# Gate logits of a vision tower's expert layer made as expert rows on 32-column tiles and turned back, with the fifth hidden chunk placed ahead of the turned gates

## The chip, the cores and the metric

The kernel runs on the 8 cores of one Trainium2 chip. Each core computes two of the sixteen images and shares nothing with the others. The metric is the device time in microseconds of the slowest core.

## What is computed

The reference, cut to what matters (shapes of one core: two images of 1024 tokens, 64 channels, 8 heads, 16 experts with 128 hidden units each, two experts per token):

```python
h = patches @ W.T + b + pos_embed                 # 1024 x 64 per image
x = layernorm(h)
k, v = ln_per_head(x), ln_per_head(x)             # heads of 8 channels
h = h + (x @ (k.T @ v / N) per head) + x
x = layernorm(h)
gate_logits = x @ gate_w + gate_b                 # 1024 x 16
topk_vals, topk_idx = top_k(gate_logits, 2)
topk_w = softmax(topk_vals)
hid = relu(x @ w1 + b1)                           # all 16 experts, 2048 units
moe = sum over the two chosen experts of topk_w * (hid @ w2 + b2)
h = h + layernorm(x + moe) * gamma + beta
```

## The kernel before, in words

Tokens lie in pairs: an image's 1024 tokens are 8 blocks of 128, and two blocks (2 x 64 channels) share the 128 partitions of a turned tile. So `xs[k]`, the normalised and turned tokens of image k, is 128 x 512: rows 0 to 63 hold the channels of four even blocks, rows 64 to 127 those of four odd ones. Each of its four 128 x 128 pieces (`pair_of(j)`) is a pair of blocks.

The feed-forward part is dense over the experts. The 2048 hidden units are 16 chunks of 128 (8 units of each of the 16 experts). `hidden(k, c)` (L1075) makes chunk c of image k as two tiles, one from each half of the rows, 64 rows by 512 columns each, into two of four PSUM banks (`hid`). A tile is numbered g = 32k + 2c + n. Every tile is relued, has its bias added, and is multiplied by its gates `gt[k][n]`, 128 x 512, in one of two ways: VectorE does it in one operation out of PSUM (L805), or ScalarE relus (L502) and GpSimd multiplies (L396). GpSimd has the tiles with g % 8 in 1, 3, 5. The first eight tiles (`EARLY`) come before the gates are there, so ScalarE relus all of them into SBUF and they are gated later. `combine(k, c)` (L1110) multiplies the two gated tiles of a chunk by `w2` and adds them up in one PSUM bank: two matrices of 64 columns, one on array columns 0 to 63 and one on 64 to 127.

A bank of `hid` is free for tile g once tile g - 4 was relued or gated (`bank_free`, L1064). VectorE takes its tiles in a written order, `DVE_FIRST` = 8, 10, 0, 2, 12, 4, 14, 15, 6, 7, then the rest in rising order. GpSimd takes 1, 3, 5, 9, 11, 13 and so on. ScalarE may be four of GpSimd's relued tiles ahead (`RRING`).

The gates come from the logits. `gate_logits(k)` (L1040) takes each of the four 128 x 128 pieces of `xs` as stationary matrix and streams `gate_w`, 128 x 32 (block diagonal, so that both blocks of a pair come out at once), into `logit_bank[k]`: tokens on partitions, 8 x 16 logits in a row. `top_values(k)` on VectorE (L739) adds the gate bias into SBUF, takes the eight highest of each block (L746), and the gap of the first two. GpSimd turns the gap into the softmax (L374, L376), VectorE finds the indices (L761), marks the experts, weighs them and spreads the gates to the 128 units of a chunk (L785, two halves). TensorE turns them (`turn_gates(k, n)`, L1052: four transposes each), and they are copied to `gt`.

Everything on every engine is in an order written out by hand; each engine runs its own list and waits on semaphores. TensorE's list for the first image around the change is: gate logits, hidden chunks 0 and 1, the Gram matrix of image 1, chunk 2, times_v, chunk 3, turn_gates(0, 0), times_k, turn_gates(0, 1), chunks 4 to 7, then combine 0 and 1. For the second: chunks 14 and 15 of image 0, gate_logits(1), combine 8 and 9, hidden(1, 0) and (1, 1), combine 10 to 13, turn_gates(1, 0) and (1, 1). `gram`, `times_v` and `times_k` (L986 to L1011) belong to image 1's attention.

Of the kernel before, what the change touches and what calls it, by code (L numbers as in the profile page):

```python
# [12 lines left out]
P = 128  # L13
# [5 lines left out]
C = 64  # L19
# [11 lines left out]
GROUP_CHUNKS = 2  # L31
GROUP = GROUP_CHUNKS * TILES
LAST_SLOTS = 2
PARTS = ((0, 2), (2, 3), (3, 4))
# [21 lines left out]
FIXED = EULER + T  # L56
GATE_W, B1, K_W, V_W, PER_ROW = 0, 2 * NE, 2 * NE + CHUNKS, 2 * NE + CHUNKS + 1, 2 * NE + CHUNKS + 2
GAMMA, BETA, GATE_B, VECTORS = 0, C, 2 * C, 2 * C + NE

# [20 lines left out]
def tower(nc, patches, tok_w, pos, vectors, kv_bias, per_row, w1, w2, b2, eye_in, fixed, centre, out):  # L80
    with ExitStack() as ctx:  # L81
# [7 lines left out]
        def sem(name):  # L89
# [12 lines left out]
        gam, bet = vectors_sb[:, GAMMA:GAMMA + C], vectors_sb[:, BETA:BETA + C]  # L102
        gbias = vectors_sb[:, GATE_B:GATE_B + NE]
        per_row_sb = sb("per_row_sb", [P, PER_ROW])
        gate_w = per_row_sb[:, GATE_W:GATE_W + 2 * NE]
        b1s = per_row_sb[:, B1:B1 + CHUNKS]
        k_w, v_w = per_row_sb[0:C, K_W:K_W + 1], per_row_sb[0:C, V_W:V_W + 1]
# [28 lines left out]
        std2, rstd2, shift2 = (each(x, [P, T]) for x in ("std2", "rstd2", "shift2"))  # L136
        logit, gates = (each(x, [P, T * NE]) for x in ("logit", "gates"))
        hits, gats = (each(x, [P, 2, T, NE]) for x in ("hits", "gats"))
# [55 lines left out]
        rstd2_ready, shift2_ready, xn_ready = sem("rstd2_ready"), sem("shift2_ready"), sem("xn_ready")  # L194
        x_turned, x_ready = sem("x_turned"), sem("x_ready")
        logits_done, logit_ready, top_ready, gap_ready, egap_ready, gden_ready, wt1_ready, wt2_ready = (
            sem(x) for x in ("logits_done", "logit_ready", "top_ready", "gap_ready", "egap_ready", "gden_ready",
# [228 lines left out]
        def _(act):  # L426
# [124 lines left out]
            for g in range(B * STEP):  # L551
                if g < EARLY or on_pool(g):
                    relu(g)
                if g == 3:
                    copy_m(1)
                if g == 5:
                    copy_t(1)
                if g == 7:
                    copy_gates(0, 1)
                if g == 23:  # L560
                    root_again(1, 0)
                    root_again(1, 1)
# [12 lines left out]
                if g == 51:
                    scale_last(0)
# [7 lines left out]
        def _(dve):  # L584
# [150 lines left out]
            def copy_x():  # L735
                dve.wait_ge(x_turned, 2)
                nc.vector.tensor_copy(xs[0][:, half_of(1)], x_bank[0][1][:, 0:W // 2]).then_inc(x_ready, 1)

            def top_values(k):  # L739
                dve.wait_ge(logits_done, k + 1)  # L740
                dve.wait_ge(vectors_in, 16)
                nc.vector.tensor_tensor(experts(logit[k]), logit_bank[k][:, 0:T * NE].rearrange("p (t e) -> p t e", e=NE),
                                        over_blocks(gbias, NE), ALU.add).then_inc(logit_ready, 1)
                dve.wait_ge(logit_ready, k + 1)
                for t in range(T):
                    last = nc.vector.max(top[k][:, t, :], logit[k][:, t * NE:(t + 1) * NE])  # L746
                last.then_inc(top_ready, 1)
                dve.wait_ge(top_ready, k + 1)
                nc.vector.tensor_tensor(gap[k][:, :], top[k][:, :, 1], top[k][:, :, 0], ALU.subtract).then_inc(gap_ready, 1)  # L749
# [124 lines left out]
            add_deviations(1)  # L874
            invert_deviations(1)
            top_values(0)
            mark_experts(0)
# [80 lines left out]
        def _(pe):  # L958
# [82 lines left out]
            def gate_logits(k):  # L1041
# [5 lines left out]
                for j in range(TT):  # L1047
                    last = nc.tensor.matmul(logit_bank[k][:, j * 2 * NE:(j + 1) * 2 * NE], xs[k][:, pair_of(j)],  # L1048
                                            gate_w, start=True, stop=True)
                last.then_inc(logits_done, 1)  # L1050

# [137 lines left out]

            hidden(0, 0)  # L1190
            hidden(0, 1)
            gram(1)
            hidden(0, 2)
            times_v(1)
            hidden(0, 3)
            turn_gates(0, 0)
            times_k(1)
            turn_gates(0, 1)
            hidden(0, 4)
            hidden(0, 5)  # L1200
# [21 lines left out]
            gate_logits(1)  # L1222
            combine(0, 8)
            combine(0, 9)
            hidden(1, 0)
# [79 lines left out]
```

## Time and profile before

| | us |
|---|---|
| median of 3 runs | 106.14 (105.57 to 106.28) |
| profiled execution | 106.42 |
| its span, first to last instruction, slowest core | 104.6 |
| spans of the 8 cores | 102.2 to 104.6 |
| TensorE busy in the span | 96.6 (92%) |

The span is what the profile shows of one core; the device time has 1.8 us more around it. In a row of the timeline, the first number is the start in us from the span's start, the second the length; then engine, line, operation, tile written <- tiles read, and shapes. "PE" is a matmul and "PEld" the load of its stationary matrix. A matmul of this kernel's fp32 type is recorded as two passes, a transpose as one, so x8 on L1084 is four tiles. Rows of one line overlap with the next line's by the tail of the last matmul; the time a piece of work takes on TensorE is read from start to start.

### The profile page before, as it was taken

To read this page: it belongs to the slowest core of one execution; us is meant where nothing else is said; L and a number is where in the kernel's file an instruction comes from. 1 tells how busy PE (TensorE), PEld (TensorE's weight loads), DVE (VectorE), ACT (ScalarE), POOL (GpSimd) and SP (SyncE) were. 2 spreads that over 40 slices of the span, in tenths; PEclk is the share of its full clock that TensorE was granted. 3 is DMA by queue.
4 is the path that set the end of the run, shared out by engine and by line. 5 is a ranking of instruction groups with operands and counts; after the bars stand their busy time and mean duration, and the time that the engine had idled before them with its cause. 6 is when DMAs were issued, how large, how long until landed. Compare 5 with 4: busy or idle time off the path is not lost.

```text
span 104.6 us, 1663 instructions; the slowest of 8 cores (102.2 to 104.6 us)
## 1 busy us (share of the span) xinstructions
PE 96.6 (92%) x518; PEld 51.1 (49%) x518; DVE 67.0 (64%) x240; ACT 37.1 (35%) x92; POOL 49.1 (47%) x53
## 2 busy tenths in 40 slices
PE   6895999998999999999999999999999999998940
PEld 6784997887556324433245334323433233235830
DVE  0229895998884699959619895583246554438181
ACT  0502523313488623222981204222421851320440
POOL 2023407400630899999400780956913788814000
PEclk9999999999999999999999999999999999999999
DMA  1899800000000000000000000000000002000011
GB/s 26 223 212 312 288 24 3 6 0 0 0 0 0 0 6 0 0 3 0 3 0 0 0 3 6 0 0 0 0 0 0 0 0 100 6 0 0 0 44 60
DMA packets 2059, 3.47 MB, mean 33 GB/s; under 512 B 385, under 2 KB 1282, under 8 KB 1922
## 3 DMA queue, kind: packets, MB, share of 16 engines
q1 hardware_dynamic: 1474, 2.86, 9.3%
q10 hardware_dynamic: 576, 0.50, 1.8%
q8 instruction: 4, 0.07, 0.3%
q14 instruction: 5, 0.04, 0.1%
HBM read 2.84 MB, written 0.52 MB: 32 GB/s over the span
## 4 chain that ended last, share of the span: by engine, by line
PE 66%; DVE 9%; DMA 7%; issue 6%; POOL 5%; ACT 2%; POOLq 1%; SPq 1%; DVEq 0%
PE hid L1084 24%; PE py L1099 15%; PE m L1099 8%; DMA xin<-in_patches 7%; POOL hg L396 3%; PE m L971 3%; PE m L962 2%; PE m L1060 2%; PE m L1048 2%; DVE xn L731 2%; DVE h L702 2%; ACT yn L512 2%; DVE res L940 1%; POOLq L81 1%; POOL yg L384 1%
## 5 line engine op out<-in xcount | busy, mean ns | idle before, releaser
L805 DVE SCALAR_TENSOR_TENSOR hg<-hid,nb,gt 128x512 f32<-128x512 f32 x35 | 25.4, 747 | 20.5 <-PE hid L1084 11.5
L1084 PE MATMUL hid<-xs,w1f 64*128 64x512 f32 x128 | 32.9, 618 | 0.1
L396 POOL TENSOR_TENSOR hg<-rl,gt 128x512 f32<-128x512 f32 x21 | 26.4, 1275 | 13.7 <-ACT rl L502 10.7
L502 ACT ACTIVATE rl<-hid,per_row_sb 128x512 f32<-128x512 f32 x21 | 14.4, 687 | 29.9 <-PE hid L1084 26.1
L1084 PEld LDWEIGHTS hid<-xs,w1f 64*128 64x128 f32 x128 | 11.4, 185 | 17.7 <-issue 12.5
L1099 PE MATMUL py<-hg,w2f 128*64 128x512 f32 (+1 forms) x80 | 17.6, 561 | 0.4 <-POOL hg L396 0.4
L1099 PE MATMUL m<-hg,w2f 128*64 128x512 f32 (+1 forms) x80 | 14.0, 473 | 0.0
L962 PE MATMUL m<-ones 128*128 128x128 f32 x74 | 12.8, 325 | 1.0 <-POOL ones L314 1.0
L962 PEld LDWEIGHTS m<-ones 128*128 128x128 f32 x74 | 11.5, 230 | 1.5 <-POOL ones L314 1.0
L1099 PEld LDWEIGHTS py<-hg,w2f 128*64 128x64 f32 x80 | 5.0, 136 | 10.3 <-issue 7.8
L1099 PEld LDWEIGHTS m<-hg,w2f 128*64 128x64 f32 x80 | 4.8, 136 | 7.5 <-issue 7.2
L374 POOL TENSOR_TENSOR egap<-fixed_sb,gap 128x8 f32<-128x8 f32 x2 | 3.3, 1652 | 7.3 <-DVE gap L749 7.3
L502 ACT ACTIVATE hg<-hid,per_row_sb 128x512 f32<-128x512 f32 x8 | 5.0, 686 | 2.8 <-PE hid L1084 2.8
L396 POOL TENSOR_TENSOR hg<-hg,gt 128x512 f32<-128x512 f32 x3 | 3.7, 1279 | 4.6 <-ACT gt L495 4.6
L331 POOL TENSOR_TENSOR hcen<-hc,hmc 128x512 f32<-128x512 f32 x2 | 2.1, 1072 | 6.6 <-DVE hmc L648 6.6
L323 POOL TENSOR_TENSOR posb<-pos_in_sb,embed_w 128x256 f32<-128x256 f32 x2 | 1.5, 762 | 6.0 <-DMA pos_in_sb<-in_pos 6.0
L336 POOL TENSOR_TENSOR naug<-hc,rden 128x512 f32<-128x512 f32 x1 | 1.1, 1078 | 6.5 <-DVE rden L673 6.5
L971 PE MATMUL m<-embed_w,xin 128*128 128x176 f32 x8 | 2.7, 521 | 1.3 <-DMA xin<-in_patches 1.3
L799 DVE SCALAR_TENSOR_TENSOR hg<-hg,nb,m 128x512 f32<-128x512 f32 x5 | 3.5, 741 | 0.0
L495 ACT ACTIVATE gt<-m 128x512 f32<-128x512 f32 x3 | 1.7, 596 | 4.8 <-PE m L1060 4.8
L971 PE MATMUL hid<-embed_w,xin 128*128 128x176 f32 x8 | 2.7, 517 | 0.6 <-DVE embed_w L594 0.6
L590 DVE TENSOR_REDUCE embed_w<-embed_w 128x24 f32<-128x192 f32 x1 | 0.4, 353 | 4.4 <-DMA embed_w<-in_tok_w 4.4
(150 smaller groups left out, 113.4 us busy)
## 6 DMA issues: line engine op xcount, KB each, us to landing
w1f<-in_w SPq DMA_DIRECT2D x1, 1024.0 KB, 10.8
w2f<-in_w SPq DMA_DIRECT2D x1, 512.0 KB, 8.6
xin<-in_patches ACTq DMA_DIRECT2D x1, 256.0 KB, 3.9
pos_in_sb<-in_pos SPq DMA_DIRECT2D x1, 256.0 KB, 5.9
xin<-in_patches SPq DMA_DIRECT2D x1, 256.0 KB, 7.7
out<-res SPq DMA_DIRECT2D x1, 256.0 KB, 2.0
out<-res SPq DMA_DIRECT2D x2, 128.0 KB, 2.0
fixed_sb<-in_fixed ACTq DMA_DIRECT2D x1, 140.0 KB, 7.8
```

The costliest lines, as they stand in the source:

```text
L331: nc.gpsimd.tensor_tensor(heads(hcen[k]), heads(hc[k]), per_head(hmc[k]), ALU.add).then_inc(hcen_ready, 1)
L374: nc.gpsimd.tensor_tensor(egap[k][:, :], euler, gap[k][:, :], ALU.pow).then_inc(egap_ready, 1)
L396: nc.gpsimd.tensor_tensor(hg[g % HRING][:, :], relued(g)[:, :], gt[k][n][:, :], ALU.mult).then_inc(gated_pool, 1)
L502: nc.scalar.activation(relued(g)[:, :], hid[g % GROUP][:, :], ACT.Relu, bias=b1s[:, c:c + 1]).then_inc(relu_done, 1)
L512: last = nc.scalar.activation(yn[k][:, block_of(t)], m[0][:, block_of(t)], ACT.Copy, scale=rstd3[k][:, t:t + 1])
L702: last = nc.vector.scalar_tensor_tensor(h2[k][:, block_of(t)], bank[:, first:first + C], rstd1[k][:, t:t + 1], h[k][:, block_of(t)], ALU.m ...
L799: nc.vector.scalar_tensor_tensor(hg[g][:, :], hg[g][:, :], nb1[:, c:c + 1], gate_bank[0][n][:, :], ALU.add, ALU.mult).then_inc(gated_dve, 1)
L805: nc.vector.scalar_tensor_tensor(hg[g % HRING][:, :], hid[g % GROUP][:, :], nb1[:, c:c + 1], gt[k][n][:, :], ALU.max, ALU.mult).then_inc(g ...
L962: nc.tensor.matmul(bank[:, 0:P], ones[:, :], ones[:, :], start=True, stop=True)
L971: last = nc.tensor.matmul(embed_bank[k][half][:, i * PAIR:(i + 1) * PAIR], xin[k][:, pair_of(half * HALF_PAIRS + i)], embed_w[:, 0:PAIR], ...
L1084: nc.tensor.matmul(hid[(g + n) % GROUP][:, :], w1f[rows, pair_of(c)], xs[k][rows, :], start=True, stop=True).then_inc(s_done, 1)
L1099: last = nc.tensor.matmul(y[n * C:(n + 1) * C, 0:columns.stop - columns.start], w2f[:, block_of(c)], hg[(g + n) % HRING][:, columns], star ...
```

## The change

The gate logits swap roles. `gate_w` (128 x 32) is now stationary and each piece of `xs` streams, 128 columns. Each of the four matmuls writes 32 partitions of its own (`logit_bank[k][j*32:(j+1)*32, 0:128]`), that is, each stands on 32 columns of the array. The result has experts on rows, so the gate bias is one value per partition. A new operation adds it and copies the 128 x 128 result to SBUF (`take_logit_rows`): on VectorE for image 0, on ScalarE for image 1, after the relu of tile 29. A new transpose (`turn_logits`) turns it back into the same bank, and `top_values` copies it out with a plain copy in place of the addition. The turn stands on TensorE behind `hidden(0, 0)` for image 0 and behind `combine(0, 8)` for image 1.

Second, chunk 4 of image 0 moves from behind the turned gates to ahead of them, and `times_k(1)` moves from between the two turns to behind them.

The gate bias moves from the broadcast `vectors` (144 to 128 columns) to a column of `per_row` (50 to 51).

```diff
-                    last = nc.tensor.matmul(logit_bank[k][:, j * 2 * NE:(j + 1) * 2 * NE], xs[k][:, pair_of(j)],
-                                            gate_w, start=True, stop=True)
-                last.then_inc(logits_done, 1)
+                    last = nc.tensor.matmul(logit_bank[k][j * 2 * NE:(j + 1) * 2 * NE, 0:P], gate_w, xs[k][:, pair_of(j)],
+                                            start=True, stop=True, skip_group_check=True)
+                last.then_inc(rows_done, 1)
+
+            def turn_logits(k):
+                pe.wait_ge(rows_ready, k + 1)
+                nc.tensor.transpose(logit_bank[k][:, 0:P], turned_logit[k][:, :], eye).then_inc(logits_done, 1)
...
+            def take_logit_rows():
+                act.wait_ge(rows_done, 2)
+                nc.scalar.activation(turned_logit[1][:, :], logit_bank[1][:, 0:P], ACT.Identity,
+                                     bias=gate_bias).then_inc(rows_ready, 1)
...
+            def take_logit_rows():
+
+                dve.wait_ge(rows_done, 1)
+                nc.vector.tensor_scalar(turned_logit[0][:, :], logit_bank[0][:, 0:P], gate_bias, None,
+                                        ALU.add).then_inc(rows_ready, 1)
+
             def top_values(k):
                 dve.wait_ge(logits_done, k + 1)
-                dve.wait_ge(vectors_in, 16)
-                nc.vector.tensor_tensor(experts(logit[k]), logit_bank[k][:, 0:T * NE].rearrange("p (t e) -> p t e", e=NE),
-                                        over_blocks(gbias, NE), ALU.add).then_inc(logit_ready, 1)
+                nc.vector.tensor_copy(logit[k][:, :], logit_bank[k][:, 0:T * NE]).then_inc(logit_ready, 1)
...
             hidden(0, 0)
+            turn_logits(0)
             hidden(0, 1)
             gram(1)
             hidden(0, 2)
             times_v(1)
             hidden(0, 3)
+            hidden(0, 4)
             turn_gates(0, 0)
+            turn_gates(0, 1)
             times_k(1)
-            turn_gates(0, 1)
-            hidden(0, 4)
             hidden(0, 5)
...
             gate_logits(1)
             combine(0, 8)
+            turn_logits(1)
             combine(0, 9)
```

TensorE's order before, from image 0's logits (L1048) to hidden chunk 7 (L1084 is the hidden tiles, x2 to a chunk; L996 gram, L1004 times_v, L1060 the gate turns, L1009 and L1011 times_k):

```order
L1048 MATMUL m<-per_row_sb,xs 128x32 x4
L1084 MATMUL hid<-xs,w1f 128x512 x4
L996 MATMUL m<-naug 65x65 x8
L1084 MATMUL hid<-xs,w1f 128x512 x2
L1004 MATMUL m<-kvaug,maug 65x64
L1084 MATMUL hid<-xs,w1f 128x512 x2
L1060 MATMUL m<-eye_sb,spread 128x128 x4
L1009 MATMUL py<-eye_sb,fixed_sb 128x64
L1011 MATMUL py<-tm,kvaug 128x64
L1060 MATMUL m<-eye_sb,spread 128x128 x4
L1084 MATMUL hid<-xs,w1f 128x512 x8
```

The same stretch now (L1063 logits, L1103 hidden tiles, L1069 the turn of the logits, L1011 gram, L1019 times_v, L1079 the gate turns, L1024 and L1026 times_k):

```order
L1063 MATMUL m<-xs,per_row_sb 32x128 x4
L1103 MATMUL hid<-xs,w1f 128x512 x2
L1069 MATMUL m<-eye_sb,turned_logit 128x128
L1103 MATMUL hid<-xs,w1f 128x512 x2
L1011 MATMUL m<-naug 65x65 x8
L1103 MATMUL hid<-xs,w1f 128x512 x2
L1019 MATMUL m<-kvaug,maug 65x64
L1103 MATMUL hid<-xs,w1f 128x512 x4
L1079 MATMUL m<-eye_sb,spread 128x128 x8
L1024 MATMUL py<-eye_sb,fixed_sb 128x64
L1026 MATMUL py<-tm,kvaug 128x64
L1103 MATMUL hid<-xs,w1f 128x512 x6
```

The pair of chunks 0 and 1 is split by a transpose, chunk 4 joins chunk 3, the eight gate turns stand together, and three chunks are left behind them.

TensorE's order before around image 1's logits (L1099 is combine):

```order
L1084 MATMUL hid<-xs,w1f 128x512 x4
L1048 MATMUL m<-per_row_sb,xs 128x32 x4
L1099 MATMUL py<-hg,w2f 64x512 x4
L1084 MATMUL hid<-xs,w1f 128x512 x4
L1099 MATMUL py<-hg,w2f 64x512 x8
L1060 MATMUL m<-eye_sb,spread 128x128 x8
```

And now (L1118 is combine):

```order
L1103 MATMUL hid<-xs,w1f 128x512 x4
L1063 MATMUL m<-xs,per_row_sb 32x128 x4
L1118 MATMUL py<-hg,w2f 64x512 x2
L1069 MATMUL m<-eye_sb,turned_logit 128x128
L1118 MATMUL py<-hg,w2f 64x512 x2
L1103 MATMUL hid<-xs,w1f 128x512 x4
L1118 MATMUL py<-hg,w2f 64x512 x8
L1079 MATMUL m<-eye_sb,spread 128x128 x8
```

The turn splits the pair of combines; the gate turns keep their place in the list.

## Rows read from the trace of the kernel before

**Rows 1.** The page's head and its busy times.

```profile
span 104.6 us, 1663 instructions; the slowest of 8 cores (102.2 to 104.6 us)
PE 96.6 (92%) x518; PEld 51.1 (49%) x518; DVE 67.0 (64%) x240; ACT 37.1 (35%) x92; POOL 49.1 (47%) x53
```

**Rows 2.** Windows: stretch, its length, then each engine's busy us.

```profile
35.60:41.60 6.00, 6.00 (x24) 2.09 (x24) 5.99 (x10) 2.06 (x3) 6.00 (x6) 1.00 0.01 3
63.60:94.00 30.40, 30.40 (x140) 10.67 (x139) 14.85 (x22) 11.18 (x23) 18.00 (x16) 1.00 0.03 10
```

**Rows 3.** Timeline, TensorE's matmuls from image 0's logits to chunk 5.

```profile
25.40 1.05 PE L1048 MATMUL m<-per_row_sb,xs 128*128 128x32 f32 x8 [0.20 <-ACT xs L491]
...
26.38 1.99 PE L1084 MATMUL hid<-xs,w1f 64*128 64x512 f32 x8
...
28.30 1.16 PE L996 MATMUL m<-naug 128*65 128x65 f32 x16
...
29.39 1.13 PE L1084 MATMUL hid<-xs,w1f 64*128 64x512 f32 x4
...
30.45 0.33 PE L1004 MATMUL m<-kvaug,maug 65*65 65x64 f32 x2
...
30.71 1.13 PE L1084 MATMUL hid<-xs,w1f 64*128 64x512 f32 x4
...
31.77 0.66 PE L1060 MATMUL m<-eye_sb,spread 128*128 128x128 f32 x4
...
32.35 0.43 PE L1009 MATMUL py<-eye_sb,fixed_sb 64*128 64x64 f32 x2
...
33.52 4.08 PE L1084 MATMUL hid<-xs,w1f 64*128 64x512 f32 x16
```

**Rows 4.** Timeline, TensorE at chunk 6 and at chunks 8 and 9.

```profile
35.59 0.30 PEld L1084 LDWEIGHTS hid<-xs,w1f 64*128 64x128 f32 x4 [0.90 <-DVE hg L805]
...
39.40 2.29 PE L1084 MATMUL hid<-xs,w1f 64*128 64x512 f32 x8
...
41.62 1.16 PE L1024 MATMUL m<-am,ht 128*128 128x128 f32 x8
```

**Rows 5.** Timeline, the other engines in image 0's gate chain and first gated tiles.

```profile
26.49 0.29 DVE L742 TENSOR_TENSOR logit<-m,vectors_sb 128x128 f32<-128x128 f32 x1 [0.66 <-PE m L1048]
...
30.55 1.26 ACT L502 ACTIVATE hg<-hid,per_row_sb 128x512 f32<-128x512 f32 x2 [0.48 <-PE hid L1084]
...
31.06 0.77 DVE L785 COPY spread<-gates 128x512 f32<-128x512 f32 x2
...
32.46 0.69 DVE L789 COPY gt<-m 128x512 f32<-128x512 f32 x1 [0.53 <-PE m L1060]
...
34.37 3.74 POOL L396 TENSOR_TENSOR hg<-hg,gt 128x512 f32<-128x512 f32 x3 [4.63 <-ACT gt L495]
...
34.78 1.58 DVE L805 SCALAR_TENSOR_TENSOR hg<-hid,nb,gt 128x512 f32<-128x512 f32 x2 [1.63 <-PE hid L1084]
```

**Rows 6.** Timeline, image 1's logits and gate chain.

```profile
55.24 1.08 PE L1048 MATMUL m<-per_row_sb,xs 128*128 128x32 f32 x8
...
56.24 1.94 PE L1099 MATMUL py<-hg,w2f 128*64 128x512 f32 x8
...
56.79 0.28 DVE L742 TENSOR_TENSOR logit<-m,vectors_sb 128x128 f32<-128x128 f32 x1
...
58.11 1.99 PE L1084 MATMUL hid<-xs,w1f 64*128 64x512 f32 x8
...
63.14 0.76 DVE L785 COPY spread<-gates 128x512 f32<-128x512 f32 x2
...
63.62 1.09 PE L1060 MATMUL m<-eye_sb,spread 128*128 128x128 f32 x8
...
64.64 1.08 PE L1099 MATMUL py<-hg,w2f 128*64 128x512 f32 x4
```

**Rows 7.** Timeline, column-tiled matmuls of 128 streamed columns at the end.

```profile
98.39 1.09 PE L1099 MATMUL m<-hg,w2f 128*64 128x128 f32 x16
```

More of the change, by code:

```diff
@@ L32 @@
 GROUP = GROUP_CHUNKS * TILES
+LOGITS_AT = 29
 LAST_SLOTS = 2
@@ L56 @@
 FIXED = EULER + T
-GATE_W, B1, K_W, V_W, PER_ROW = 0, 2 * NE, 2 * NE + CHUNKS, 2 * NE + CHUNKS + 1, 2 * NE + CHUNKS + 2
-GAMMA, BETA, GATE_B, VECTORS = 0, C, 2 * C, 2 * C + NE
+GATE_W, B1, K_W, V_W, GATE_B = (
+    0, 2 * NE, 2 * NE + CHUNKS, 2 * NE + CHUNKS + 1, 2 * NE + CHUNKS + 2)
+PER_ROW = GATE_B + 1
+GAMMA, BETA, VECTORS = 0, C, 2 * C
 def on_pool(g):
@@ L102, in tower @@
         gam, bet = vectors_sb[:, GAMMA:GAMMA + C], vectors_sb[:, BETA:BETA + C]
-        gbias = vectors_sb[:, GATE_B:GATE_B + NE]
         per_row_sb = sb("per_row_sb", [P, PER_ROW])
         gate_w = per_row_sb[:, GATE_W:GATE_W + 2 * NE]
-        b1s = per_row_sb[:, B1:B1 + CHUNKS]
+        b1s, gate_bias = per_row_sb[:, B1:B1 + CHUNKS], per_row_sb[:, GATE_B:GATE_B + 1]
         k_w, v_w = per_row_sb[0:C, K_W:K_W + 1], per_row_sb[0:C, V_W:V_W + 1]
@@ L136, in tower @@
         std2, rstd2, shift2 = (each(x, [P, T]) for x in ("std2", "rstd2", "shift2"))
-        logit, gates = (each(x, [P, T * NE]) for x in ("logit", "gates"))
+        logit, turned_logit, gates = (each(x, [P, T * NE]) for x in ("logit", "turned_logit", "gates"))
         hits, gats = (each(x, [P, 2, T, NE]) for x in ("hits", "gats"))
@@ L195, in tower @@
         x_turned, x_ready = sem("x_turned"), sem("x_ready")
+        rows_done, rows_ready = sem("rows_done"), sem("rows_ready")
         logits_done, logit_ready, top_ready, gap_ready, egap_ready, gden_ready, wt1_ready, wt2_ready = (
@@ L567, in _ @@
                     copy_x(1, 1)
+                if g == LOGITS_AT:
+                    take_logit_rows()
                 if g == 33:
@@ L875, in _ @@
             invert_deviations(1)
+            take_logit_rows()
             top_values(0)
@@ L1283 @@
         "pos": np.asarray(L0_tok_pos_embed).reshape(P, T * C),
-        "vectors": np.concatenate([np.asarray(v) for v in (L0_ffn_gamma, L0_ffn_beta, L0_ffn_gate_b)]),
+        "vectors": np.concatenate([np.asarray(v) for v in (L0_ffn_gamma, L0_ffn_beta)]),
         "kv_bias": np.concatenate([k_b, k_b, v_b]),
         "per_row": np.concatenate([gate_w_twice, b1, np.tile(k_w, 2)[:, None],
-                                   np.tile(v_w, 2)[:, None]], axis=1),
+                                   np.tile(v_w, 2)[:, None], np.tile(np.asarray(L0_ffn_gate_b), T)[:, None]], axis=1),
         "w1": np.concatenate([w1, w1]),
```

## The prediction

> **What bounds the kernel now.** I read the page's busy times first: TensorE is busy 96.6 of 104.6 us, the next engine 67.0 [rows 1]. That says that TensorE's list nearly is the time, but not whether TensorE sets the pace or waits in small pieces. So the windows came next. From 63.60 to 94.00 TensorE is busy for all of 30.40 us and VectorE for half; there every us that TensorE arrives later or earlier is a us of the end. From 35.60 to 41.60 it looks as full, but VectorE has 5.99 of 6.00 and GpSimd 6.00 of 6.00 as well [rows 2]. Then the timeline, reading TensorE from start to start. At chunk 6 its weight load stood idle 0.90 us until VectorE's tile 8 was through, and chunks 8 and 9 took 39.40 to 41.62, 2.22 us, where two chunks elsewhere (26.38 to 28.30) take 1.92: 0.30 us of waiting for tiles 14 and 15 [rows 3, 4]. So for image 0 up to 41.6 VectorE's list of tiles sets the pace, from the moment it can start on it. For image 1 the critical place is 63.62: the gate turns begin 0.05 us after the first spread (the first half of the row at 63.14, some 0.43) is ready [rows 6]. TensorE and the gate chain arrive together there.
>
> Both of the change's savings on TensorE must therefore be followed to these two places: tile 10 on VectorE and the turn at 63.62.
>
> **Prices on TensorE.** Hidden: two chunks in a row 1.92, one alone 29.39 to 30.45, 1.06: 0.86 a chunk and 0.20 for entering and leaving, which I halve, 0.10 each [rows 3]. Combine: two chunks 56.24 to 58.11, 1.87, so 0.15 at the ends with the same 0.86 [rows 6]. Transposes: four 31.77 to 32.35, 0.58 [rows 3]; eight 63.62 to 64.64, 1.02 [rows 6]: 0.11 each and 0.14 at the ends. A single one is then 0.25. It isn't shown alone; the ends are 0.11 (a transpose within a run) and 0.26 (times_v alone, two short passes, 30.45 to 30.71 [rows 3]). I take 0.25. Its result is there 0.33 after its start (0.66 less three steps).
>
> The old logits cost 0.98 (25.40 to 26.38 [rows 3]) and 1.00 (55.24 to 56.24 [rows 6]): eight weight loads of 128 columns. The new ones are eight passes of 128 streamed columns, 0.11 each by the transposes' step, on four column tiles. No row shows four at once. If they ran one after another: 8 x 0.11 + 0.15 = 1.03. If two at once, as where 16 such passes take 1.09 with the tail [rows 7], eight steps of 0.11, so 4 x 0.11 + 0.15 = 0.59. If four at once: 2 x 0.11 + 0.12 = 0.34. Even combine's two tiles of 512 columns, each on its own data, don't slow each other (eight passes of 4 x 0.11 would be 3.5 us alone, and take 1.87 [rows 6]), so nothing in the rows hints at a limit of two. I take 0.34 and keep 0.59 and 1.03 for the range.
>
> The Trainium skill, in TensorE: Matmul & The Clock Gate, Part 3 (packing small matmuls), says that a pack of tiles lasts about one matmul and 4 ns for every further tile; by it the sum would be as with 0.34. The same table has four packed tiles at 3.07 times and three at 2.38 times one, not at 4 and 3; by that, as an estimate, the logits would take 0.05 to 0.1 more. For combine's pair the trace agrees with the first.
>
> **Image 0.** Logits 0.98 to 0.34: -0.64. The turn splits the run of chunks 0 and 1: +0.20 for the ends and +0.25: +0.45. Chunks 1 to 3 are 0.19 earlier. VectorE's new copy with the bias (some 0.28, by the addition of 0.29 on the same shape [rows 5]) starts near 25.85 and ends at 26.15, under chunk 0, so TensorE doesn't wait: the turn begins at 25.40 + 0.34 + 1.06 = 26.80. Its result is there at 27.13, and VectorE takes the logits out from 27.16, where it took them at 26.49: the gate chain is 0.65 later.
>
> Chunk 4 now follows chunk 3 directly. Tile 9 needs the bank of tile 5, and the relus of 4 and 5 end at 30.55 + 1.26 = 31.81 [rows 5]. On the same clock chunk 4 would start at 30.71 + 0.96 = 31.67 [rows 3]. So its second tile waits 0.20 (with 0.05 from release to start), and its weight load stands bare again, 0.10: +0.30. Both sides of this move with the 0.19, so the wait stays. The turns then begin at 31.77 - 0.19 + 0.30 + 0.86 = 32.74. The first spread is ready at 31.06 + 0.43 + 0.65 = 32.14: 0.60 of cover. Beyond that, every 0.1 that the chain is late would be 0.1 for all.
>
> The rest of the list is a permutation: two runs of four turns and times_k take 31.77 to 33.52, 1.75; eight turns are 1.02 and times_k the remainder of 0.73, so 1.75 again [rows 3, 6]. Chunk 5 keeps its place, and ends at its old time - 0.64 + 0.45 + 0.30 = +0.1.
>
> Now VectorE. Tile 8 needs the gates: turned from 32.74, copied 33.42 to 34.12, tile 8 at 34.15 where it was 34.78. That is the gain of the placement. But tile 10 is second in the list and needs chunk 5. Before, it began at 36.36 - 0.75 = 35.61, when tile 8 was done; chunk 5 was done at about 35.5 (tile 8's operation had waited for chunk 4 until 34.7, by its row [rows 5], and a chunk is 0.86 more). Now chunk 5 is done at 35.60 and tile 10 begins at 35.64. VectorE idles 0.75 between them and then has the same list to tile 15, for which chunk 9 waits. What was won ahead of it is spent in idling. GpSimd began at 34.37 [rows 5] behind the second half of the gates; that half's turns now end at 33.8 where they ended at 33.6 (32.74 + 1.02, and 33.52 - 0.10, each with a tail of 0.1 to 0.2), so it begins 0.23 later, which delays the relu of tile 11, the second bank of chunk 7, and TensorE to 39.63 at chunk 8, in time for the wait on tile 15 at 40.59. Image 0: +0.03; with no price at that bank 0.08 less.
>
> **Image 1.** Logits 1.00 to 0.34: -0.66. The turn splits combine 8 and 9: +0.15 +0.25 = +0.40. TensorE is at the gate turns 0.26 earlier, at 63.36. The chain: logits begin at 55.24 and their last result is there at 55.65; ScalarE, idle then, copies by 55.97; combine 8 holds TensorE from 55.58 to 56.59; turn, result at 56.92; VectorE copies at 56.95. Before it began at 56.79, straight behind tile 31 and not when TensorE was done [rows 6]. So the chain is 0.13 to 0.16 later, and with it GpSimd's softmax, its two tiles behind that, and the spreads. First spread 63.70, turns at 63.75 and not 63.62: +0.13, with TensorE standing 0.39 us before them. From there TensorE is dense and the shift reaches the end.
>
> **Sum.** +0.03 + 0.13 = +0.16. On the profiled execution that is 106.42 + 0.16 = 106.58. The median of the runs shown is 0.28 below it, so 106.3. The smaller `vectors` and the wider `per_row` cost nothing: both are in long before 25 us. The plain copy for the addition has the same shape and length.
>
> **Rivals.** (a) The time saved on TensorE reaches the end: the waits at tile 10 and at 63.62 are not where I put them. Then -0.19 for image 0, -0.34 for the wait at chunk 6 that goes (35.59 against 33.52 + 0.10 + 1.72 = 35.34, and 0.10 of bare load), -0.26 for image 1: -0.79, 105.35; with the 0.30 at chunk 9 too, 105.05. For it: TensorE is 92% busy, and tile 8 does start 0.6 earlier. Against it: VectorE's 5.99 of 6.00 and the 0.05 us at 63.62.
>
> (b) Slower: the four column tiles run one after another. Logits 1.03, so +0.69 in both images: chunk 5 and tile 10 +0.72, the chain of image 1 +0.13 + 0.69. Together +1.54, 107.7. Each 0.1 on the logits costs 0.2, so this decides from 0.8 us on. Against it: combine's two at once. That the change doesn't shorten the logits at all is this same case.
>
> (c) Two at once: 0.59, +0.25 twice, 106.8: no change still.
>
> **How the numbers follow.** Forecast 0.62 (range 106.0 to 106.6), (c) 0.14, (a) 0.15, (b) 0.09. About 1%, 1.06 us, is what a measurement of this kernel can tell from no change. (a) reaches that only at its far end, 105.05, or with a low median; (b) mostly does. Faster 0.10, same 0.80, slower 0.10. The range runs from 105.3 to 107.1: all of the forecast and (c), (a) at its first price, most of what lies below (b).
>
> **What would show it.** In the profile after: TensorE from the first logits to chunk 0 about 0.34; a single transpose run of 0.25; VectorE's tile 8 near 34.15 and tile 10 near 35.64 with idle time ended by TensorE's hidden tile; the attention matmuls of image 1 (41.62 before) within 0.1 of their place; before the image 1 turns some 0.4 us of idle TensorE ended by VectorE's spread. If tile 10 starts before 35.4, or these turns before 63.5, the sum is wrong, and (a) is nearer. If the logits take 0.8 or more, (b).

## The result, and the profile after

Over 20 runs of each on the same chips, the changed kernel takes 1.0044 times as long as before (95% interval 1.0023 to 1.0065), about 0.46 us more (0.24 to 0.69). The medians over all runs are 106.44 us against 105.78; some runs fall in a slower state of the chip, and every ratio in this document is taken over the others alone. The change is slower by less than the 1% that bounds "no change" here. The forecast was +0.16 us and 106.3, in a range of 105.3 to 107.1.

The spans of the eight cores (102.5 to 104.9 us after) can't show a difference of this size. The first logits start between 23.0 and 25.4 us from core to core, in both kernels; on the slowest core the chain of work ahead of them begins with the load of an image's patches (7.66 us before, 7.05 after). From there on the cores are alike. So I cut the run at three starts on TensorE: the first logits, image 1's attention matmuls, and image 1's first gate turn. On each of the eight cores a stretch between two of them has the same length within 0.04 us.

| starts on the slowest core | first logits | attention | gate turns | span's end |
|---|---|---|---|---|
| before (timeline, [rows 3, 4, 6]) | 25.40 | 41.62 | 63.62 | 104.6 |
| after | 25.36 | 41.70 | 63.90 | 104.9 |
| stretches before | | 16.22 | 22.00 | 41.0 |
| stretches after | | 16.34 | 22.20 | 41.0 |

The profile has +0.12 us for image 0, +0.20 for image 1, and nothing behind the gate turns: +0.32, within the interval of the timed runs.

TensorE's busy time fell from 96.6 [rows 1] to 94.3 us, but that fall isn't the change's. Busy times from the page of the changed kernel:

```profile
span 104.9 us, 1667 instructions; the slowest of 8 cores (102.5 to 104.9 us)
...
PE 94.3 (90%) x520; PEld 47.6 (45%) x520; DVE 67.4 (64%) x241; ACT 37.7 (36%) x93; POOL 49.1 (47%) x53
```

Cut at the first logits (windows; the second number is the length, the third TensorE's busy time), the two kernels have the same busy time behind that point:

```profile
25.40:104.60 79.20, 74.72 (x386) 31.44 (x386) 50.23 (x163) 29.75 (x71) 42.90 (x38) 1.00 0.02 8
25.36:104.90 79.54, 74.70 (x388) 30.48 (x388) 50.66 (x164) 30.14 (x72) 42.90 (x38) 0.99 0.02 8
```

The first line is the kernel before, the second the changed one. The 2.3 us of the page's fall lie ahead of the logits (21.9 and 19.6 us), where the cores of one kernel differ as much (19.2 to 21.9 before). Behind them the work that went away doesn't show as a lower busy time, and the 0.34 us of greater length are idle time. What a piece of work costs is therefore read from start to start below.

Image 0, timeline of the changed kernel (L1063 logits, L1069 their turn, L1103 hidden chunks, L1079 gate turns, L510 relu, L819 and L399 gated tiles, L1039 attention):

```profile
25.36 0.42 PE L1063 MATMUL m<-xs,per_row_sb 128*32 128x128 f32 x8 [0.20 <-ACT xs L494]
25.71 1.13 PE L1103 MATMUL hid<-xs,w1f 64*128 64x512 f32 x4
25.84 0.35 DVE L752 TENSOR_SCALAR turned_logit<-m,per_row_sb 128x128 f32<-128x128 f32 x1
...
26.77 0.33 PE L1069 MATMUL m<-eye_sb,turned_logit 128*128 128x128 f32 x1
...
27.03 1.13 PE L1103 MATMUL hid<-xs,w1f 64*128 64x512 f32 x4
27.14 0.29 DVE L757 COPY logit<-m 128x128 f32<-128x128 f32 x1 [0.95 <-PE m L1069]
...
30.50 2.28 PE L1103 MATMUL hid<-xs,w1f 64*128 64x512 f32 x8
...
31.71 0.76 DVE L799 COPY spread<-gates 128x512 f32<-128x512 f32 x2
...
32.72 1.09 PE L1079 MATMUL m<-eye_sb,spread 128*128 128x128 f32 x8
...
34.13 0.75 DVE L819 SCALAR_TENSOR_TENSOR hg<-hid,nb,gt 128x512 f32<-128x512 f32 x1
...
34.47 3.36 PE L1103 MATMUL hid<-xs,w1f 64*128 64x512 f32 x12
34.58 3.74 POOL L399 TENSOR_TENSOR hg<-hg,gt 128x512 f32<-128x512 f32 x3 [4.19 <-ACT gt L503]
35.70 0.75 DVE L819 SCALAR_TENSOR_TENSOR hg<-hid,nb,gt 128x512 f32<-128x512 f32 x1 [0.81 <-PE hid L1103]
...
41.70 1.16 PE L1039 MATMUL m<-am,ht 128*128 128x128 f32 x8
```

Against [rows 3 to 5]: the logits take 0.35 (25.36 to 25.71) where they took 0.98. A single turn takes 0.26 (26.77 to 27.03). Chunks 3 and 4 take 32.72 - 30.50 = 2.22, not the 1.92 of an undisturbed pair: the 0.30 for the bank of tile 5. The first spread is ready near 32.14, well ahead of the turns at 32.72. Tile 8 is gated at 34.13, and then VectorE stands 0.81 us, ended by TensorE's hidden tile: tile 10 waits for chunk 5. The time won ahead of this row ends in it.

Image 1, the same kernel's timeline:

```profile
55.32 0.43 PE L1063 MATMUL m<-xs,per_row_sb 128*32 128x128 f32 x8
...
55.67 1.08 PE L1118 MATMUL py<-hg,w2f 128*64 128x512 f32 x4
55.81 0.37 ACT L498 ACTIVATE turned_logit<-m,per_row_sb 128x128 f32<-128x128 f32 x1 [0.52 <-PE m L1063]
...
56.68 0.33 PE L1069 MATMUL m<-eye_sb,turned_logit 128*128 128x128 f32 x1
56.94 1.08 PE L1118 MATMUL py<-hg,w2f 128*64 128x512 f32 x4
57.05 0.29 DVE L757 COPY logit<-m 128x128 f32<-128x128 f32 x1
...
60.27 2.51 POOL L399 TENSOR_TENSOR hg<-rl,gt 128x512 f32<-128x512 f32 x2
60.34 0.20 DVE L767 RECIPROCAL wts<-gden 128x8 f32<-128x8 f32 x1 [0.21 <-POOL gden L379]
60.58 0.99 DVE L769 TENSOR_TENSOR wts<-egap,wts 128x8 f32<-128x8 f32 x1
61.65 1.41 DVE L790 TENSOR_TENSOR gats<-hits,wts 128x256 f32<-128x256 f32 x1
...
63.42 0.76 DVE L799 COPY spread<-gates 128x512 f32<-128x512 f32 x2
63.90 0.86 PEld L1079 LDWEIGHTS m<-eye_sb,spread 128*128 128x128 f32 x8 [1.26 <-DVE spread L799]
63.90 1.09 PE L1079 MATMUL m<-eye_sb,spread 128*128 128x128 f32 x8 [0.38 <-DVE spread L799]
```

From the logits' start to the copy out on VectorE it is now 1.73 us, where it was 56.79 - 55.24 = 1.55 [rows 6]. The whole chain comes 0.18 us later with it, and TensorE, which now arrives early, stands in front of the spread (the last two rows).

These rows show something the prediction did not use. The two operations L769 and L790 take 0.99 and 1.41 us here. In the kernel before they were as long (the first two rows), while image 0's same two take 0.17 and 0.43 (the last two, from the changed kernel):

```profile
60.31 0.98 DVE L755 TENSOR_TENSOR wts<-egap,wts 128x8 f32<-128x8 f32 x1
61.38 1.40 DVE L776 TENSOR_TENSOR gats<-hits,wts 128x256 f32<-128x256 f32 x1
...
30.67 0.17 DVE L769 TENSOR_TENSOR wts<-egap,wts 128x8 f32<-128x8 f32 x1
30.93 0.43 DVE L790 TENSOR_TENSOR gats<-hits,wts 128x256 f32<-128x256 f32 x1
```

For image 1, GpSimd's two gated tiles (27 and 29) run beside them. They take 1.25 us each and end near 61.53 and 62.78; the two operations end 0.04 and 0.28 us after these ends. The reciprocal at 60.34, which has one input, takes its 0.20 us beside tile 27 all the same. The Trainium skill, in SBUF — State Buffer (SBUF: two separate sides), says that a VectorE operation with two inputs in SBUF and a GpSimd operation that reads SBUF exclude each other for a whole instruction. The durations agree, and e5 moves the collision by moving the tiles.

### The profile page after: what moved, and what is told of

Its sections match the earlier page's. It is cut to its first block, busy times and chain, and to the rows that moved or that the text cites. A ratio compares the mean times of both kernels' runs of the same rounds, so it can differ in the third digit from the quotient of the medians.

```text
span 104.9 us, 1667 instructions; the slowest of 8 cores (102.5 to 104.9 us)
## 1 busy us (share of the span) xinstructions
PE 94.3 (90%) x520; PEld 47.6 (45%) x520; DVE 67.4 (64%) x241; ACT 37.7 (36%) x93; POOL 49.1 (47%) x53
## 4 chain that ended last, share of the span: by engine, by line
PE 56%; DVE 17%; issue 7%; DMA 7%; POOL 6%; ACT 2%; POOLq 1%; SPq 1%; DVEq 0%
PE hid L1103 23%; PE py L1118 11%; PE m L1118 8%; DMA xin<-in_patches 7%; POOL hg L399 3%; PE m L1079 2%; DVE xn L741 2%; POOL egap L377 2%; DVE h L712 2%; ACT yn L520 2%; DVE res L955 1%; PE m L986 1%; DVE gats L790 1%; POOLq L84 1%; POOL yg L387 1%
## 5 line engine op out<-in xcount | busy, mean ns | idle before, releaser
L819 DVE SCALAR_TENSOR_TENSOR hg<-hid,nb,gt 128x512 f32<-128x512 f32 x35 | 25.4, 746 | 19.7 <-PE hid L1103 10.7
L1103 PE MATMUL hid<-xs,w1f 64*128 64x512 f32 x128 | 33.5, 621 | 0.0
L399 POOL TENSOR_TENSOR hg<-rl,gt 128x512 f32<-128x512 f32 x21 | 26.4, 1272 | 13.6 <-ACT rl L510 10.5
L510 ACT ACTIVATE rl<-hid,per_row_sb 128x512 f32<-128x512 f32 x21 | 14.4, 687 | 28.7 <-PE hid L1103 27.2
L1103 PEld LDWEIGHTS hid<-xs,w1f 64*128 64x128 f32 x128 | 11.8, 185 | 17.3 <-issue 12.0
L1118 PE MATMUL py<-hg,w2f 128*64 128x512 f32 (+1 forms) x80 | 17.8, 562 | 0.4 <-POOL hg L399 0.4
L1118 PE MATMUL m<-hg,w2f 128*64 128x512 f32 (+1 forms) x80 | 14.0, 473 | 0.0
L977 PEld LDWEIGHTS m<-ones 128*128 128x128 f32 x74 | 11.0, 218 | 2.4 <-POOL ones L317 1.0
L1118 PEld LDWEIGHTS py<-hg,w2f 128*64 128x64 f32 x80 | 4.9, 136 | 10.0 <-issue 7.4
L1118 PEld LDWEIGHTS m<-hg,w2f 128*64 128x64 f32 x80 | 4.8, 136 | 7.5 <-issue 7.2
L510 ACT ACTIVATE hg<-hid,per_row_sb 128x512 f32<-128x512 f32 x8 | 5.1, 685 | 2.5 <-PE hid L1103 2.4
L399 POOL TENSOR_TENSOR hg<-hg,gt 128x512 f32<-128x512 f32 x3 | 3.7, 1272 | 4.2 <-ACT gt L503 4.2
L986 PE MATMUL m<-embed_w,xin 128*128 128x176 f32 x8 | 1.5, 326 | 2.3 <-DMA xin<-in_patches 2.3
L527 ACT ACTIVATE sq<-hid 128x64 f32<-128x64 f32 x6 | 1.3, 223 | 4.8 <-PE hid L1159 4.8
```

The source lines that it names most:

```text
L399: nc.gpsimd.tensor_tensor(hg[g % HRING][:, :], relued(g)[:, :], gt[k][n][:, :], ALU.mult).then_inc(gated_pool, 1)
L510: nc.scalar.activation(relued(g)[:, :], hid[g % GROUP][:, :], ACT.Relu, bias=b1s[:, c:c + 1]).then_inc(relu_done, 1)
L819: nc.vector.scalar_tensor_tensor(hg[g % HRING][:, :], hid[g % GROUP][:, :], nb1[:, c:c + 1], gt[k][n][:, :], ALU.max, ALU.mult).then_inc(g ...
L977: nc.tensor.matmul(bank[:, 0:P], ones[:, :], ones[:, :], start=True, stop=True)
L986: last = nc.tensor.matmul(embed_bank[k][half][:, i * PAIR:(i + 1) * PAIR], xin[k][:, pair_of(half * HALF_PAIRS + i)], embed_w[:, 0:PAIR], ...
L1103: nc.tensor.matmul(hid[(g + n) % GROUP][:, :], w1f[rows, pair_of(c)], xs[k][rows, :], start=True, stop=True).then_inc(s_done, 1)
```

## The experiments

The theory: image 0's pace is set by VectorE's list from tile 10 on, which waits for chunk 5; image 1's by the gate chain. The rival: TensorE's list counts one for one, so the added turns and switches are what costs. Each kernel ran 10 to 13 times beside the kernel before, e10 four times. "Stretches" are, on the slowest core, first logits to attention and attention to gate turns; behind the gate turns all kernels take 41.0 to 41.1 us on that core.

| kernel | stretches | sum against before | ratio of times (95%) |
|---|---|---|---|
| before | 16.22, 22.00 | | |
| the change | 16.34, 22.20 | +0.32 | 1.0044 (1.0023 to 1.0065) |
| e1 rows only | 16.68, 22.19 | +0.65 | 1.0064 (1.0028 to 1.0100) |
| e2 chunk only | 16.50, 22.00 | +0.28 | 0.9995 (0.9948 to 1.0041) |
| e3 rows for image 0 | 16.33, 22.00 | +0.11 | 0.9991 (0.9953 to 1.0030) |
| e4 tile 0 first | 16.18, 22.19 | +0.15 | 1.0005 (0.9968 to 1.0042) |
| e5 GpSimd's tiles first | 16.34, 21.75 | -0.13 | 0.9987 (0.9960 to 1.0014) |
| e6 before, tiles first | 16.21, 22.02 | +0.01 | 1.0001 (0.9984 to 1.0019) |
| e7 both | 16.17, 21.75 | -0.30 | 0.9976 (0.9957 to 0.9995) |
| e8 turn at once | 16.33, 22.17 | +0.28 | 1.0030 (1.0008 to 1.0053) |
| e9 both, turn at the switch | 16.17, 21.60 | -0.45 | 0.9961 (0.9933 to 0.9990) |
| e10 one column tile | 16.95, 22.83 | +1.56 | 1.0119 (1.0082 to 1.0156) |

### e1, the rows alone

```diff
             hidden(0, 3)
-            hidden(0, 4)
             turn_gates(0, 0)
-            turn_gates(0, 1)
             times_k(1)
+            turn_gates(0, 1)
+            hidden(0, 4)
             hidden(0, 5)
```

> The logits as rows, with chunk 4 and times_k left where they were. Theory (VectorE's tile list sets image 0's pace, the gate chain image 1's): TensorE reaches the first gate turn at 31.58 on the clock of before, but the gate chain is 0.65 us late, so the turn waits for the spread until 32.2; tile 8 and tile 10 start 0.4 us later than before. From first logits to image 1's attention 16.6 to 16.7 us (before 16.22, the change 16.34); from there to image 1's gate turns 22.2 as in the change. In all +0.6 us against before, slower than the full change by 0.3. Rival (TensorE's own work counts one for one): the full change permutes the same pieces, so this is as long as the full change or 0.3 us shorter, since chunk 4's bank wait is gone.

Measured 16.68 and 22.19, as the theory has it. The first gate turn waited for the spread, and tiles 8 and 10 stood back to back behind it (timeline):

```profile
31.61 0.66 PE L1079 MATMUL m<-eye_sb,spread 128*128 128x128 f32 x4 [0.56 <-DVE spread L799]
...
34.62 1.58 DVE L819 SCALAR_TENSOR_TENSOR hg<-hid,nb,gt 128x512 f32<-128x512 f32 x2 [1.63 <-PE hid L1103]
```

The first logits of that core began at 24.78, so the turn is 6.83 us after them; before it was 31.77 - 25.40 = 6.37. The rows make the gate chain 0.69 later (the first spread starts 31.71 - 25.36 = 6.35 after the logits in the change, 31.06 - 25.40 = 5.66 before), and with chunk 4 behind the turns TensorE waits for it. The move of chunk 4 is therefore needed by the rows: it takes 0.34 us off this stretch, from 16.68 to 16.34.

### e2, the move alone

```diff
             hidden(0, 3)
+            hidden(0, 4)
             turn_gates(0, 0)
+            turn_gates(0, 1)
             times_k(1)
-            turn_gates(0, 1)
-            hidden(0, 4)
             hidden(0, 5)
```

> Only the move: logits as in before, chunk 4 ahead of the turned gates and times_k behind them. Theory: chunk 4's second tile waits 0.2 us for the relu of tile 5 and loads bare again (0.1), chunk 5 ends 0.3 us later than before, tile 10 with it: first logits to attention 16.5 (before 16.22); the rest unchanged at 22.00. In all +0.3 us. Rival (the early tile 8 is worth what it gains, 0.34 us of TensorE's wait at chunk 6): no change or up to 0.3 us faster.

Measured 16.50 and 22.00: the theory's +0.28, and the rival's gain is absent. The ratio's interval (0.9948 to 1.0041) is too wide to tell them apart by itself; the stretches do, on all eight cores. Tile 8 began 0.44 earlier than before, counted from the logits (33.75 - 24.81 = 8.94, before 34.78 - 25.40 = 9.38), and tile 10 began 0.28 later (35.30 - 24.81 = 10.49, before 10.21):

```profile
33.75 0.75 DVE L805 SCALAR_TENSOR_TENSOR hg<-hid,nb,gt 128x512 f32<-128x512 f32 x1
...
35.30 0.75 DVE L805 SCALAR_TENSOR_TENSOR hg<-hid,nb,gt 128x512 f32<-128x512 f32 x1 [0.81 <-PE hid L1084]
```

### e3, the rows for image 0 only

```diff
             def gate_logits(k):
...
+                if k == 1:
+                    for j in range(TT):
+                        last = nc.tensor.matmul(logit_bank[k][:, j * 2 * NE:(j + 1) * 2 * NE], xs[k][:, pair_of(j)],
+                                                gate_w, start=True, stop=True)
+                    last.then_inc(logits_done, 1)
+                    return
...
             combine(0, 8)
-            turn_logits(1)
             combine(0, 9)
```

> The full change for image 0 only; image 1's logits and their bias as in before, no turn between combine 8 and 9. Theory: first logits to attention as in the change, 16.34; from there to image 1's gate turns back to 22.00. In all +0.12 us against before, 0.2 faster than the change. Rival (image 1's turn costs nothing, since TensorE saves 0.26 there): as the change, or 0.2 us slower.

What is not shown of the edit puts image 1's bias, its addition and its copy back as well. Measured 16.33 and 22.00. Image 1's rows cost the whole 0.20 us of its stretch, although they take about 0.25 us off TensorE's own list there (e5's 21.75 against e6's 22.02; both are set by that list).

### e4, tile 0 ahead of tile 10

```diff
-DVE_FIRST = (8, 10, 0, 2, 12, 4, 14, 15, 6, 7)
+DVE_FIRST = (8, 0, 10, 2, 12, 4, 14, 15, 6, 7)
```

> The full change with VectorE's list 8, 0, 10, 2 for 8, 10, 0, 2: the early tile 0 is gated while chunk 5 is being made. Theory: VectorE's 0.8 us of idling between tiles 8 and 10 is filled, tiles 14 and 15 are 0.65 us earlier, and chunk 9 no longer waits for them; chunk 7 still waits for tiles 10 and 11. First logits to attention 16.34 - 0.16 = 16.18; the rest 22.20. In all 0.16 us faster than the change, +0.15 against before. Rival (GpSimd's later start or TensorE's own list sets the pace there): first logits to attention stays at 16.34.

Measured 16.18 and 22.19. Exchanging two numbers in VectorE's list is worth 0.16 us, with TensorE's list untouched, and chunks 8 and 9 are back at the 1.92 of an undisturbed pair (39.08 to 41.00; 39.62 to 41.70, 2.08, in the change):

```profile
35.16 0.75 DVE L819 SCALAR_TENSOR_TENSOR hg<-hid,nb,gt 128x512 f32<-128x512 f32 x1 [0.15 <-PE hid L1103]
...
39.08 1.99 PE L1103 MATMUL hid<-xs,w1f 64*128 64x512 f32 x8
...
41.00 1.16 PE L1039 MATMUL m<-am,ht 128*128 128x128 f32 x8
```

VectorE's idle time ahead of tile 10 is down from 0.81 to 0.15. Tile 10 itself begins no earlier (35.16 - 24.82 = 10.34 us after the logits, as in the change); what is gained is tile 0, done ahead of it, so that tiles 14 and 15 come earlier. TensorE's arrival at chunk 8 stays as late as in the change, 14.26 us after the logits where it was 14.00 before. By the rows that is the bank of tile 11, whose relu follows GpSimd's first tile, and GpSimd starts 0.25 later. No run tests this next bound.

### e5, GpSimd's tiles 27 and 29 ahead of image 1's softmax

```diff
                 if on_pool(g):
                     gate_tile(g)
...
-                if g == 25:
+                if g == 29:
                     exp_gap(1)
```

> The full change, with GpSimd's softmax of image 1 (exp_gap) behind its tiles 27 and 29 and not ahead of them. In the trace of the change VectorE's weights took 0.99 us and the weighing 1.41 us while those two tiles ran on GpSimd, where the same two operations take 0.17 and 0.43 for image 0. Theory: the tiles are done before the gap is there, the two operations fall to 0.17 and 0.43, image 1's gate chain is 1.8 us shorter, and TensorE doesn't wait at the gate turns (0.45 us in the change): attention to gate turns 22.20 - 0.43 = 21.77. In all 0.4 us faster than the change, 0.1 faster than before; now the saving on TensorE counts. Rival (the two operations are slow for another reason, or the tiles come later in GpSimd's list and hold something else): 22.2 or more.

Measured 16.34 and 21.75: with this move the changed kernel is 0.13 us faster than before by the stretches (the ratio's interval holds 1). The two operations fell to 0.17 and 0.43 as expected. But the chain became only 0.9 us shorter, not 1.8: the exclusion moved to another VectorE operation that now meets tile 29, the second `unit_bias`, 1.30 us where it took 0.22 in the change, and that delays tile 31 and the copy of the logits. TensorE's list was then the later one at the turns (spread ready at 61.56 + 0.43, turns at 62.50), so this cost nothing.

```profile
54.41 1.27 POOL L399 TENSOR_TENSOR hg<-rl,gt 128x512 f32<-128x512 f32 x1 [0.47 <-ACT rl L510]
54.46 1.30 DVE L828 TENSOR_TENSOR unit_bias<-wb,b2f 128x64 f32<-128x64 f32 x1
...
57.01 0.28 DVE L757 COPY logit<-m 128x128 f32<-128x128 f32 x1
...
60.52 0.17 DVE L769 TENSOR_TENSOR wts<-egap,wts 128x8 f32<-128x8 f32 x1
60.78 0.43 DVE L790 TENSOR_TENSOR gats<-hits,wts 128x256 f32<-128x256 f32 x1
...
61.56 0.76 DVE L799 COPY spread<-gates 128x512 f32<-128x512 f32 x2
...
62.50 1.09 PE L1079 MATMUL m<-eye_sb,spread 128*128 128x128 f32 x8
```

### e6, the same move in the kernel before

The same line as e5, in the kernel before.

> The kernel before, with the same move on GpSimd. Theory: image 1's gate chain is 1.8 us shorter as well, but TensorE was at the gate turns only 0.01 us ahead of it, so nothing is won: attention to gate turns 21.99 (before 22.00), in all no change. The saving of the logits (0.26 us there) shows only once the chain is out of the way. Rival (the shorter chain helps by itself, through the gating behind it): 0.2 us or more faster than before.

Measured 16.21 and 22.02, ratio 1.0001 (0.9984 to 1.0019). The chain did get shorter (the spread is ready at 61.66 + 0.43 = 62.09), and the turns came at 62.84 from TensorE's own list. Without the rows a shorter chain is worth nothing; without a shorter chain (the change) the rows are worth nothing. Together (e5) they give 0.25 us for image 1. That is what two bounds at the same point look like.

### e7, both moves

The lines of e4 and e5 together.

> The full change with both: tile 0 ahead of tile 10 on VectorE, and GpSimd's tiles 27 and 29 ahead of image 1's softmax. Theory: the two add up, 16.18 + 21.77; in all 0.6 us faster than the change and 0.25 to 0.3 faster than before. Rival: one of them only moves the wait to the next place, and the sum is that of the other alone.

Measured 16.17 and 21.75, ratio 0.9976 (0.9957 to 0.9995): they add up. This version is faster than the kernel before, by an interval that doesn't reach 1, and by the stretches 0.62 us faster than the change.

### e8, the turn directly behind image 1's logits

```diff
             gate_logits(1)
-            combine(0, 8)
             turn_logits(1)
+            combine(0, 8)
             combine(0, 9)
```

> The full change with image 1's turn directly behind its logits and combine 8 after both. Theory: TensorE waits some 0.5 us for ScalarE's copy, the turned logits are there by 56.5 on the clock of before, ahead of VectorE's end with tile 31, so the logits are copied at 56.8 as in before and the chain is back at its old time; but TensorE, with 0.37 for the logits, the wait and the turn, is now 0.1 to 0.2 us later at the gate turns than before: attention to gate turns 22.1 to 22.2, as the change or 0.1 shorter. Rival (what sets the turns is not the chain but TensorE's list): 22.20 + 0.5 less the splitting of the combines, 22.5.

Measured 16.33 and 22.17. The stretch is within the 22.1 to 22.2 of the expectation. TensorE stood 0.49 us for ScalarE's copy, and the bound changed sides: the spread was ready at 62.29 + 0.43 = 62.72, the turns came at 62.94 from TensorE's own list.

```profile
55.31 0.33 PE L1069 MATMUL m<-eye_sb,turned_logit 128*128 128x128 f32 x1 [0.49 <-ACT turned_logit L498]
...
62.29 0.76 DVE L799 COPY spread<-gates 128x512 f32<-128x512 f32 x2
...
62.94 1.09 PE L1079 MATMUL m<-eye_sb,spread 128*128 128x128 f32 x8
```

### e9, both moves, and the turn where TensorE changes over anyhow

```diff
             gate_logits(1)
             combine(0, 8)
-            turn_logits(1)
             combine(0, 9)
+            turn_logits(1)
             hidden(1, 0)
```

> The kernel with both moves (tile 0 first, GpSimd's tiles first), and image 1's logits turned behind combine 9, where TensorE changes from combine to hidden chunks anyhow, so that no pair of combines is split. If only TensorE's list counts there, 0.15 us less than with both: attention to gate turns 21.60. Theory: the gate chain, which ends 0.5 us ahead of TensorE in the kernel with both (first spread at 61.43, turns at 61.95), becomes 0.8 us later (combine 9 is 0.86) and sets the turns again: 21.75 - 0.5 + 0.8, 22.05 to 22.1, 0.3 us slower than with both.

My expectation missed: 16.17 and 21.60, the number for "only TensorE's list counts". I had counted the delay of the turn as a delay of the chain. But in e7 the turn had been waiting, not VectorE: the logits were turned by 55.51 + 0.33 = 55.84 and copied only at 56.79, when VectorE was done with tile 31 (the first two rows, from e7). Here the turn comes late and is still in time (the other rows, from e9):

```profile
55.51 0.33 PE L1069 MATMUL m<-eye_sb,turned_logit 128*128 128x128 f32 x1
56.79 0.27 DVE L757 COPY logit<-m 128x128 f32<-128x128 f32 x1
...
56.46 0.33 PE L1069 MATMUL m<-eye_sb,turned_logit 128*128 128x128 f32 x1
56.88 0.28 DVE L757 COPY logit<-m 128x128 f32<-128x128 f32 x1
...
61.43 0.76 DVE L799 COPY spread<-gates 128x512 f32<-128x512 f32 x2
...
62.22 1.09 PE L1079 MATMUL m<-eye_sb,spread 128*128 128x128 f32 x8
```

The 0.15 us of not splitting a pair of combines came in full. This is the best version of the study: 0.45 us faster than before by the stretches, ratio 0.9961 (0.9933 to 0.9990).

### e10, all four logit matmuls on one column tile

```diff
-                    last = nc.tensor.matmul(logit_bank[k][j * 2 * NE:(j + 1) * 2 * NE, 0:P], gate_w, xs[k][:, pair_of(j)],
+                    last = nc.tensor.matmul(logit_bank[k][0:2 * NE, pair_of(j)], gate_w, xs[k][:, pair_of(j)],
                                             start=True, stop=True, skip_group_check=True)
```

> The full change, but its four matmuls of each image's logits all stand on the first 32 array columns and write four stretches of columns of 32 partitions; the added copy and the turn are as in the change and take the first stretch alone, so the gates are made from other numbers than the logits. Theory: the passes then run one after another, 8 x 0.107 + 0.15 = 1.0 us in place of 0.36; chunk 5 and tile 10 are 0.65 later: first logits to attention 16.34 + 0.65 = 17.0; image 1's turn is 0.65 later: attention to gate turns 22.20 + 0.65 = 22.85. In all 1.3 us slower than the change, 1.6 than before: rival (b) of the prediction made to happen. Rival (matmuls on one column tile overlap as well, or the waits elsewhere swallow the difference): the change's times within 0.3 us.

Measured 16.95 and 22.83, and the logits 1.03 with the tail where the change has 0.42:

```profile
24.41 1.03 PE L1063 MATMUL m<-xs,per_row_sb 128*32 128x128 f32 x8 [0.20 <-ACT xs L494]
```

Of the logits this kernel uses only the first stretch, so it leaves out three quarters of them and its output is not the reference's; the work of every engine is otherwise as in the change. 0.61 us more on the logits cost 0.61 in image 0 and 0.63 in image 1. This prices the prediction's slower rival at +1.56 against before by the stretches, ratio 1.0119 (1.0082 to 1.0156), and shows that it is the four column tiles that keep it away.

## Why the prediction was right, and by how much it was off

The forecast, no change within 1%, holds: +0.46 us by the timed runs (0.24 to 0.69), +0.32 by the profile, +0.16 forecast. The places are the forecast ones; the size was half of what the profile has, and the timed interval leaves it out. That the forecast 106.3 lies so near the measured 106.44 is luck: it was counted from a median of three runs, 106.14, where twenty gave 105.78.

- **Prices on TensorE.** Logits 0.34, measured 0.35 for both images; of the three cases four at once was the right one. A single turn 0.25, measured 0.26. The splits 0.20 and 0.15: a chunk by itself took 1.06 (25.71 to 26.77), twice that is 0.20 more than the pair's 1.92, and e9 against e7 shows the 0.15. The rule of the Trainium skill, in TensorE: Matmul & The Clock Gate, Part 3 (a pack lasts about one matmul and 4 ns for every further tile), agrees with two passes in 0.35. Of the further 0.05 to 0.1 us estimated from that part's table of measured gains at most 0.04 is there, as an estimate from e10: its logits take 0.97 (24.41 to 25.38, where chunk 0 starts), eight steps of 0.11 and 0.09 for the ends, and 0.35 less 0.09 is 0.26, against two steps of 0.11.
- **Chunk 4's bank wait,** 0.30: measured 2.22 for chunks 3 and 4 against 1.92, and e2 shows it alone as +0.28.
- **Tile 8, then idling, then tile 10.** Forecast 34.15, 0.75 and 35.64; measured 34.13, 0.81 and 35.70, on a clock that has the logits 0.04 earlier. e4, which only fills this idling, takes 0.16 us off.
- **Image 0, +0.03: mis-sized, +0.12.** The term at fault is a slack at tile 10 that wasn't there. The prediction had chunk 5 done at about 35.5 in the kernel before, 0.1 ahead of tile 10's start at 35.61, because it let tile 8 wait until 34.7. The row has tile 8 at 34.78 [rows 5]; a chunk of 0.86 more is 35.64, so there too tile 10 could hardly have started earlier. All of chunk 5's lateness therefore reaches it. That lateness was 0.11 in the prediction and is 0.13 with the measured pieces (-0.63 for the logits, +0.46 for the turn and the split, +0.30 for the bank), and tile 10 began 10.34 us after the logits (35.70 - 25.36) where it was 10.21 before and 10.24 in the forecast. e2 bears this out: chunk 5 is late there by the bank's 0.30 alone, and tile 10 by 0.28. Both figures of the forecast for this image, +0.03 and 0.08 less, were too low.
- **Image 1, +0.13: mis-sized, +0.20.** The copy out began 1.73 us after the logits, not 1.71, where it was 1.55 before. ScalarE's copy took 0.37, not 0.3, which combine 8 covered. I had taken the shift of the copy as 0.13 to 0.16 and the lower end for the sum; it was 0.18, and the turns began 0.02 later still. TensorE's idle time before them, forecast at 0.39, is 0.38.
- **Rival (a),** TensorE's saving reaches the end: refuted by the result itself, and place by place: in e2 the early tile 8 gains nothing, and in e3 taking image 1's rows away again makes the kernel 0.20 us faster. Part of the saving is had once the other bounds are moved (-0.45 in e9, of the -0.79 that the prediction put on this rival).
- **Rival (b),** one after another: refuted by the logits' 0.35, and priced by e10. Each 0.1 on the logits cost 0.2, as forecast.
- **Rival (c),** two at once (0.59): refuted by the same row.

One thing stays open. The timed runs have +0.46, the stretches +0.32. The interval holds both, and the runs can't say whether anything outside the stretches is at work.

## What to carry to other kernels

When the engine with the highest busy share gets less work and the time stays, look for the points where it meets another engine's list at the same moment. Here the lists met within 0.05 us at two places, tile 10 of image 0 and the gate turns of image 1. At the second, a saving on one side alone was worth nothing (e6) or less than nothing (the change), and both sides together paid (e7, e9).

Before moving a piece of work ahead of a wait, ask what the waiting engine does second. Tile 8 came 0.6 us earlier, and tile 10 right behind it needed the chunk that had been pushed back; alone the move cost 0.28 us (e2). Exchanging two numbers in VectorE's list, so that it had other work meanwhile, won 0.16 (e4). The move pays only where it covers another delay, as it does for the later gate chain (e1).

Splitting a run of equal tiles on TensorE has a price of its own: 0.20 us for a run of hidden chunks and 0.15 for one of combines, besides the piece put between. An added transpose belongs where it changes over anyhow, if its result has the slack.

## What the runs showed of the hardware that was not expected

- VectorE's operation on 128x8 elements took 0.99 us beside GpSimd's gated tiles and 0.17 without; one on 128x256 took 1.41 against 0.43; one on 128x64 1.30 against 0.22. All three read two tensors in SBUF. Each of the long ones ended 0.04 to 0.28 us after the end of a tile on GpSimd that had started before it. Moving GpSimd's tiles cured the first two and slowed the third (e5).
- Four matmuls with 32 columns each, on four column tiles, take 0.35 us with their eight passes, 0.97 us on one tile (e10): four streams of 128 columns at once slow each other by at most 0.04 us.
